# Constants and flags of a graph attention layer padded to 128 rows; masks placed inside the slot; first values before the last scores

**Trace summary.** The page is one execution under the profiler, slowest core; times in us unless marked ns, Lnnn a source line. Parts: engine busy times, 40 slices in busy tenths (PEclk is TensorE's granted clock), DMA queues, the critical chain, the costliest instruction groups (busy, mean ns, idle before and its releaser), DMA issues. The chain is left out here.

```text
span 2177.4 us, 47943 instructions
## 1 busy us (share of the span) xinstructions
PE 2047.9 (94%) x15864; PEld 1708.9 (78%) x15864; DVE 1096.0 (50%) x1937; ACT 1035.0 (48%) x1813; POOL 725.2 (33%) x617
## 2 busy tenths in 40 slices
PE   8999997799999999999999999999999999999997
PEld 5999996677777777777777777777777777777786
DVE  3433333455555555555555555555555545555532
ACT  3323232355455555555555555555555545455543
POOL 0323220033333333333333333333333333333334
PEclk9999998799999999999999999999999999999998
DMA  6132334444354435443444444444443444444322
GB/s 199 35 95 87 91 101 113 124 130 127 113 135 130 128 109 134 120 126 117 127 114 130 119 137 116 138 112 139 114 134 109 131 120 126 126 126 127 100 72 73
DMA packets 263777, 256.08 MB, mean 118 GB/s; under 512 B 78192, under 2 KB 194160, under 8 KB 263536
## 3 DMA queue, kind: packets, MB, share of 16 engines
q1 hardware_dynamic: 259072, 252.83, 41.5%
q10 hardware_dynamic: 4464, 0.02, 0.1%
HBM read 197.94 MB, written 54.79 MB: 116 GB/s over the span
## 5 line engine op out<-in xcount | busy, mean ns | idle before, releaser
L1567 PE MATMUL bank<-kx,xt_main 128*128 128x160 f32 x4096 | 691.2, 312 | 29.7 <-issue 29.4
L1567 PEld LDWEIGHTS bank<-kx,xt_main 128*128 128x128 f32 x4096 | 586.1, 193 | 73.5 <-issue 44.9
L1268 DVE TENSOR_TENSOR sc<-bank,masks 128x320 f32<-128x320 f32 x256 | 125.8, 492 | 712.8 <-PE bank L1568 712.8
L1376 POOL TENSOR_TENSOR res<-res,xk 128x512 f32<-128x512 f32 x128 | 163.5, 1277 | 879.5 <-ACT res L1418 879.5
L1428 ACT ACTIVATE kx<-low_banks 128x1280 f32<-128x1280 f32 (+3 forms) x268 | 317.9, 1186 | 182.8 <-PE low_banks L1547 182.7
L1580 PE MATMUL bank<-ws_h,xh_main 128*128 128x512 f32 x512 | 221.8, 433 | 52.4 <-DVE res L1294 52.3
L1547 PE MATMUL low_banks<-key_tile,a_rows 32*128 32x160 f32 (+3 forms) x4288 | 221.6, 321 | 17.6 <-DVE zc L1255 12.1
L1358 POOL TENSOR_TENSOR sc<-sc,mx 128x640 f32<-128x640 f32 x128 | 160.1, 1272 | 176.0 <-DVE mx L1280 175.9
L1423 ACT ACTIVATE zc<-low_banks 41x1280 fp32r<-41x1280 f32 (+2 forms) x67 | 79.3, 1184 | 265.3 <-PE low_banks L1545 265.3
L1580 PE MATMUL bank<-ws_h,xl_main 128*128 128x512 f32 x512 | 203.1, 397 | 0.0
L1580 PE MATMUL bank<-ws_l,xh_main 128*128 128x512 f32 x512 | 202.8, 396 | 0.0
(11 more groups left out here) (145 smaller groups left out, 3095.7 us busy)
## 6 DMA issues: line engine op xcount, KB each, us to landing
rows_main<-in_x SPq DMA_DIRECT2D x256, 128.0 KB, 4.6
xs<-in_x SPq DMA_DIRECT2D x64, 512.0 KB, 4.8
xk<-in_x SPq DMA_DIRECT2D x64, 512.0 KB, 3.9
res<-c_dram SPq DMA_DIRECT2D x64, 512.0 KB, 5.8
out<-res SPq DMA_DIRECT2D x128, 256.0 KB, 2.2
adj<-in_mask_BxSxSx_ik SPq DMA_DIRECT2D x32, 440.0 KB, 7.0
adj<-in_mask_BxSxSx_ik SPq DMA_DIRECT2D x128, 110.0 KB
vbd<-v_dram SPq DMA_DIRECT2D x768, 10.0 KB
```

Source lines behind the costliest of these rows:

```text
L1268: nc.vector.tensor_tensor(o[:, :, HU * hh:HU * hh + HU, d, :], s_bank(t, a).rearrange("p (b h m) -> p b h m", b=2, m=NG), masks[:, d, p.ri ...
L1376: pool.tensor_tensor(res[:, p.par, b, :], res[:, p.par, b, :], xk[:, p.par, b, :], ALU.add).then_inc(res_ready, 1)
L1567: mm = nc.tensor.matmul(dst, xt[:, j, p.ring + b, :], kx[:, t.par, j, :, :, w, :].rearrange("p r c m -> p c r m"), start=(j == 0), stop=False)
```

**Starting point.**

| | before |
|---|---|
| median of 3 runs | 2175.47 us |
| lowest, highest | 2175.24, 2191.92 us |
| profiled execution, its time | 2179.28 us |
| its span | 2177.4 us |
| TensorE busy | 2047.9 us (94%) |
| VectorE busy | 1096.0 us (50%) |
| ScalarE busy | 1035.0 us (48%) |
| GpSimd busy | 725.2 us (33%) |
| score matmuls L1567, 4096 records | 691.2 us, mean 312 ns |
| constants matmul L1568, 512 records | 175.4 us, mean 343 ns |
| granted TensorE clock, mean | 0.981 |

**Reference program.**

```python
H, NONGT, NEG = 16, 20, -9e15

def _gat_attention(self_feat, cond_adj, label_bias, Wq, bq, Wk, bk, Wout, bout):
    kv = self_feat[:, :ng]
    qh = (self_feat @ Wq.T + bq).reshape(B, N, H, dh)
    kh = (kv @ Wk.T + bk).reshape(B, ng, H, dh)
    aff = jnp.einsum('bnhd,bmhd->bnhm', qh, kh) * (1.0 / np.sqrt(dh))
    mask = cond_adj[:, :, None, :] > 0
    aff = jnp.where(mask, aff, NEG) + label_bias[:, :, None, :]
    w = jax.nn.softmax(aff, axis=-1)
    out_t = jnp.einsum('bnhm,bmf->bnhf', w, kv)
    out = jnp.einsum('bnhf,hgf->bnhg', out_t, Wout) + bout.reshape(H, F // H)
    return out.reshape(B, N, F)

def _forward(v, q, adj, ...):
    row_zero = v.sum(-1) == 0
    q_exp = jnp.where(row_zero[..., None], 0.0, q[:, None, :])
    self_feat = jnp.concatenate([v, q_exp], -1) @ W_self.T + b_self
    output = self_feat
    for d in range(2):
        A = adj_f if d == 0 else jnp.swapaxes(adj_f, 1, 2)
        A = A[:, :, :NONGT, :]
        output = output + _gat_attention(self_feat, A.sum(-1), A @ w_bias + b_bias,
                                         Wq[d], bq[d], Wk[d], bk[d], Wout[d], bout[d])
    return v + jax.nn.relu(output)
```

**Change tried.** The constants (`zc`), flags and the tiles that make them (`zl`, `nzm`) get 128 rows or columns in place of 41; the added ones hold zeros. The second direction's mask is turned into unused columns of a low bank, in the middle of each even slot, and both masks are placed there; the copy `m1s` and its semaphore go. On TensorE the first batch's values come before the youngest scores, not after them, and VectorE reads their result before it adds the masks to those scores.

```diff
--- before.py
+++ after.py
@@ -920,8 +920,8 @@
     kx = sb("kx", [P, 2, C, NQ, 2, WIN, NG], F32)
     zc = sb("zc", [P, 2, NQ, 2, WIN, NG], F32R)
     sc = sb("sc", [P, WIN, DIRS * HM], F32)
-    zl = sb("zl", [P, NO, ZR], F32)
-    nzm = sb("nzm", [P, WIN, ZR], BF16)
+    zl = sb("zl", [P, NO, P], F32)
+    nzm = sb("nzm", [P, WIN, P], BF16)
     wt = sb("wt", [P, 2, NW * P], F32)
     adj0 = sb("adj0", [P, EDGE * NG, L], I32)
     adj1 = sb("adj1", [EDGE * NG, N, L], I32)
@@ -933,7 +933,6 @@
     cn = sb("cn", [P, N], F32)
     mk = sb("mk", [P, N], F32)
     m0s = sb("m0s", [P, EDGE, NG], F32)
-    m1s = sb("m1s", [P, EDGE, NG], F32)
     m1r = sb("m1r", [EDGE * NG, N], F32)
     masks = sb("masks", [P, DIRS, WIN, NG], F32)
     mx = sb("mx", [P, 2, DIRS * H], F32)
@@ -973,7 +972,6 @@
     masked = sem("masked")
     m_done = [sem("m0_done"), sem("m1_done")]
     pe_m1 = sem("pe_m1")
-    m1_ready = sem("m1_ready")
     mask_set = sem("mask_set")
     pe_s = sem("pe_s")
     s_added = sem("s_added")
@@ -994,6 +992,7 @@
     res_ready = sem("res_ready")
 
     OUT, TURN = bank[6], bank[7]
+    MASK = low_banks[:, 0, 2 * UN:2 * UN + EDGE * NG]
 
     class Pair:
 
@@ -1212,8 +1211,8 @@
             nc.vector.tensor_scalar(nzf[:, p.ring:p.ring + 2], sums[:], 0.0, None, ALU.not_equal).then_inc(nz_ready, 1)
             spread = nzm[:].rearrange("p w z -> p (w z)")
             for o in (0, Q):
-                a = p.ring * (ZR + 1) + o
-                nc.vector.tensor_scalar(spread[:, a:a + ZR + 2:ZR + 1], sums[:], 0.0, None,
+                a = p.ring * (P + 1) + o
+                nc.vector.tensor_scalar(spread[:, a:a + P + 2:P + 1], sums[:], 0.0, None,
                                         ALU.not_equal).then_inc(nz_ready, 1)
 
         def shape_of(d):
@@ -1237,7 +1236,7 @@
             if d == 0:
 
                 if due(g):
-                    dve.wait_ge(mask_set, 4 * g)
+                    dve.wait_ge(mask_set, 2 * g)
                 o = m0s[:].rearrange("p b m -> p (b m)")
             else:
 
@@ -1263,7 +1262,7 @@
 
                 if p.back(4).real():
                     dve.wait_ge(wt_ready, 2 * (p.n - 4) + 2)
-                dve.wait_ge(mask_set, 2 * (p.n + 1))
+                dve.wait_ge(mask_set, 2 * (p.half + 1))
             o = sc[:, p.ring:p.ring + 2, :].rearrange("p b (h d m) -> p b h d m", d=DIRS, m=NG)
             nc.vector.tensor_tensor(
                 o[:, :, HU * hh:HU * hh + HU, d, :],
@@ -1324,12 +1323,12 @@
             g = edge_group(t if t.c % 2 == 0 else t.back(1))
             if has_edges(g):
                 count_and_weigh(g, t.c % 2)
+            if soft.real():
+                take_out(soft, 0)
             if t.real():
                 add_masks(t, 0)
             if has_edges(g):
                 total_and_mask(g, t.c % 2)
-            if soft.real():
-                take_out(soft, 0)
 
         dve.wait_ge(edge_consts, 32)
         slots(dve, slot, -2)
@@ -1420,7 +1419,7 @@
         def constants_high(t):
             act.wait_ge(pe_gen, STEPS * t.n + 1)
             lo, hi = window(t)
-            nc.scalar.activation(taken(zc[0:ZR, t.par], lo, hi), generated(0, ZR, lo, hi), ACT.Copy).then_inc(z_high, 1)
+            nc.scalar.activation(taken(zc[:, t.par], lo, hi), generated(0, P, lo, hi), ACT.Copy).then_inc(z_high, 1)
 
         def keys_out(t, j):
             act.wait_ge(pe_gen, STEPS * t.n + 2 + j)
@@ -1450,25 +1449,17 @@
 
         def flags_out(p):
             act.wait_ge(pe_e, p.n + 1)
-            nc.scalar.activation(flags[0:ZR, p.ring:p.ring + 2, :], TURN[0:ZR, 0:2 * N].rearrange("p (b n) -> p b n", b=2),
+            nc.scalar.activation(flags[:, p.ring:p.ring + 2, :], TURN[:, 0:2 * N].rearrange("p (b n) -> p b n", b=2),
                                  ACT.Copy).then_inc(e_out, 1)
 
-        def mask_out(g):
-            if due(g):
-                act.wait_ge(mask_set, 4 * g)
-            act.wait_ge(pe_m1, g + 1)
-            nc.scalar.activation(m1s[:].rearrange("p b m -> p (b m)"), TURN[:, 0:EDGE * NG], ACT.Copy).then_inc(m1_ready, 1)
-
-        def place_masks(t, p):
-
-            g = edge_group(t.back(1) if p.c % 2 == 0 else t.back(2))
-            o = 2 * (p.c % 2)
-            if p.back(4).real():
+        def place_masks(t):
+
+            if t.back(3).real():
                 act.wait_ge(s_added, scored(t, 3))
-            act.wait_ge(m_done[0], g + 1)
-            act.wait_ge(m1_ready, g + 1)
-            for d, m in enumerate((m0s, m1s)):
-                nc.scalar.activation(masks[:, d, p.ring:p.ring + 2, :], m[:, o:o + 2, :], ACT.Copy).then_inc(mask_set, 1)
+            act.wait_ge(m_done[0], t.half + 1)
+            act.wait_ge(pe_gen, STEPS * (t.n + 1) + 3)
+            for d, m in enumerate((m0s[:], MASK.rearrange("p (b m) -> p b m", b=EDGE))):
+                nc.scalar.activation(masks[:, d, t.ring:t.ring + EDGE, :], m, ACT.Copy).then_inc(mask_set, 1)
 
         def slot(t):
             soft, late, nxt = t.back(3), t.back(4), t.back(-1)
@@ -1483,8 +1474,6 @@
             if soft.real():
                 high(soft, 1)
                 exponentials(soft, 0)
-            if t.c % 2 == 0 and nxt.real():
-                place_masks(t, nxt)
             if late.real():
                 weights_out(late, 1, 1)
             if has_window(nxt):
@@ -1498,6 +1487,8 @@
                 scale_condition(soft, 1)
             if nxt.real():
                 row_sums(nxt)
+            if t.c % 2 == 0 and t.real():
+                place_masks(t)
             if has_window(nxt):
                 keys_out(nxt, 1)
             if soft.real():
@@ -1509,12 +1500,6 @@
                 flags_out(nxt)
             if has_window(nxt):
                 keys_out(nxt, 3)
-            if t.c % 2 == 1:
-                g = edge_group(t.back(1))
-                if has_edges(g):
-                    mask_out(g)
-                if nxt.real():
-                    place_masks(t, nxt)
 
         slots(act, slot, -2)
 
@@ -1542,7 +1527,7 @@
                     rhs = key_tile[s, t.par, c, lo * NG:hi * NG]
                     dst = slice(c * UN + lo * NG, c * UN + hi * NG)
                     if step == 0:
-                        mm = nc.tensor.matmul(low_banks[0:ZR, r, dst], zl[s, o, :], rhs, start=True, stop=True)
+                        mm = nc.tensor.matmul(low_banks[:, r, dst], zl[s, o, :], rhs, start=True, stop=True)
                     else:
                         mm = nc.tensor.matmul(low_banks[:, r, dst], a_rows[s, o, step - 1, :], rhs, start=True, stop=True)
             mm.then_inc(pe_gen, 1)
@@ -1565,7 +1550,7 @@
                     if opening and b == 0 and j == C - 1:
                         pe.wait_ge(gen_taken, C * t.n + C)
                     mm = nc.tensor.matmul(dst, xt[:, j, p.ring + b, :], kx[:, t.par, j, :, :, w, :].rearrange("p r c m -> p c r m"), start=(j == 0), stop=False)
-                mm = nc.tensor.matmul(dst, flags[0:ZR, p.ring + b, :], zc[0:ZR, t.par, :, :, w, :].rearrange("p r c m -> p c r m"), start=False, stop=True)
+                mm = nc.tensor.matmul(dst, flags[:, p.ring + b, :], zc[:, t.par, :, :, w, :].rearrange("p r c m -> p c r m"), start=False, stop=True)
             mm.then_inc(pe_s, 1)
 
         def self_features(p, b, chunks):
@@ -1606,13 +1591,15 @@
 
             pe.wait_ge(nz_ready, 3 * p.n + 3)
             for b in range(2):
-                mm = nc.tensor.matmul(TURN[0:ZR, b * N:b * N + N], nzm[:, p.ring + b, :], identity_b[:],
+                mm = nc.tensor.matmul(TURN[:, b * N:b * N + N], nzm[:, p.ring + b, :], identity_b[:],
                                       start=True, stop=True)
             mm.then_inc(pe_e, 1)
 
-        def turn_mask(g):
-            pe.wait_ge(m_done[1], g + 1)
-            nc.tensor.transpose(TURN[:, 0:EDGE * NG], m1r[:], identity[0:EDGE * NG, 0:EDGE * NG]).then_inc(pe_m1, 1)
+        def turn_mask(t):
+
+            pe.wait_ge(gen_taken, C * (t.n + 1) + 1)
+            pe.wait_ge(m_done[1], t.half + 1)
+            nc.tensor.transpose(MASK, m1r[:], identity[0:EDGE * NG, 0:EDGE * NG]).then_inc(pe_m1, 1)
 
         def slot(t):
             soft, late, nxt = t.back(3), t.back(4), t.back(-1)
@@ -1623,8 +1610,6 @@
             if late.real():
 
                 pe.wait_ge(e_out, t.n + 1 if t.real() else PAIRS)
-                g = edge_group(t.back(2) if t.c % 2 == 0 else t.back(3))
-                pe.wait_ge(m1_ready, g + 1 if has_edges(g) else EG)
                 turn_weights(late, 1, 0)
             if t.back(2).real():
                 scores(t, 2)
@@ -1636,6 +1621,8 @@
                 values(late, 1)
             if t.back(1).real():
                 scores(t, 1)
+            if t.c % 2 == 0 and t.real():
+                turn_mask(t)
             if has_window(nxt):
                 generate(nxt, 2)
             if soft.real():
@@ -1644,32 +1631,24 @@
                 self_features(soft, 0, range(2, C))
                 turn_weights(soft, 0, 1)
```

(20 more changed lines are left out.)

**Effect.** The edit saved 10.8% of the run time.

The changed kernel takes 1944.24 us (median of four runs, 1941.41 to 1952.48); the kernel before, on the same chip, 2179.97 us. The ratio is 0.892, with a 95% interval of 0.887 to 0.897. It is faster, inside the range that was given and 12 us above the forecast.

What follows compares the result with a forecast made beforehand. The prediction took TensorE, nearly always busy in the window loop, as the bound: 2175 - 173 (padding) + 5 (first step of the keys) - 75 (waits) = 1932 us, range 1865 to 2020, faster 0.93.

Steps and rivals of the forecast that it cites:

- The drain at the constants: TensorE's window loop: each 41-row constants matmul among 128-row scores costs 0.48 us, padded 0.08 to 0.11; 2.7 us a slot.
- The rival, that the constants' type (fp32r among fp32) was the cause: Score matmuls: the drain comes from the type, so padding frees nothing; part of the about 2235 us case, slower 0.03.
- the 0.38 us counted as saved: Saving at each of five constants matmuls per slot that do not stand before 32-row matmuls.
- the 0.10 us that this run was to lose: The run of eight score matmuls behind the constants lasts 1.35 us, 0.10 more than behind another 128-row matmul.
- the 0.27 us counted: Saving at each of three constants matmuls per slot before 32-row matmuls, which keep the way out.
- 168 us for the padding: Padding in 64 slots: 173 us gained at the constants, less 5 us given back by the keys' first step.
- the first step of the keys: Now 128 columns wide, it gives back about 0.07 us a slot, 5 us in all.
- The wait before the second self features: TensorE waits 18.5 us in 22 slots there; early values and the mask inside the slot should remove most waits.
- The rival way to a slower kernel: Values, before the last scores, wait about 1 us a slot for ScalarE's transposed weights; about 2235 us, slower 0.03.
- The 12.5 us behind the turned mask: TensorE's wait behind the turned mask, which early values and the mask inside the slot should mostly remove.
- 75 us in all: Counted gain from removing both waits, out of 1.4 us a slot, 90 us in 64 slots.
- A shorter slot brings the others nearer: VectorE and ScalarE, half busy, come nearer to the edge; nothing added to the time, range widened upward.

**Why the prediction was right in its total, and wrong in two of its steps.**

The prediction was 1932 us, faster, and 1944 us were measured. The main cause of the 236 us is the padding: each constants matmul of 41 rows had held up its 128-row neighbours on TensorE, and with 128 rows it no longer does. With the padding alone the kernel took 2055.66 us against 2180.88, 125 us less. On top of it the early values with the early read of OUT brought 44 us (2055.66 to 2011.81), and the masks' new place 68 us (2011.81 to 1944.24).

**The drain at the constants: right in kind, its size 2.7 us a slot in place of 2.41.** The prediction said that each constants matmul with 41 rows drains TensorE against its neighbours of 128 rows, and costs 0.48 us in place of about 0.1. In the trace after, the weight load of the constants runs ahead of its matmul, and the distance from one run of eight to the next fell from 1.45 to 1.16 us. The four pieces of a slot's scores took 2.41 us less, where 2.7 were forecast. The rival, that the constants' type (fp32r among fp32) was the cause, is out, as the type stayed. That the hold-up is a drain of the array is the prediction's reading; the traces show the distances and the weight load. The mis-sized term is the 0.38 us counted as saved at a constants matmul with a run of eight behind it: it was 0.29 (1.45 to 1.16) up to the next run, and of the 0.10 us that this run was to lose it keeps 0.04 (1.29 us, where a run behind other 128-row matmuls lasts 1.25). At a constants matmul ahead of 32-row ones the 0.27 us counted was 0.20 (from the run's start to the constants 1.18 us before, 0.98 after). With 72 rows in place of 128 the kernel took 1939.99 us, no longer than with 128, so it isn't the difference in rows as such. The Trainium skill, TensorEngine Tiling (Array Packing), Key Properties, says that a change of the tiling mode drains TensorE; under Available Configurations it lists a mode of 64 rows beside that of 128. Read so that 72 rows count as 128 and 41 as 64, both measurements agree with it.

**What the drain gave in time: less than its size, by itself.** The prediction put down 168 us for the padding; by itself it gave 125. The trace of that kernel has the wait for VectorE's read of OUT at 66.1 us (52.3 before), the stop at the loop's turn at 38.7 us (29.4), and a lower mean clock, 0.974 for 0.981. TensorE came sooner to results that did not come sooner. The account closes (an estimate from these figures): 2.41 us in 64 slots are 154 us, less 5 us for the first step of the keys (0.68 to 0.76 us a slot), 14 us of the longer wait and 9 us of the longer stop, 126 us. Both waits shrank below their old size when the order and the masks were changed too.

**The wait before the second self features: right.** It fell from 52.3 to 2.5 us, and the values did not wait for ScalarE: that wait is 3.7 us in the whole span, 3.5 before. The rival way to a slower kernel did not come.

**The 12.5 us behind the turned mask: the step that failed.** The prediction read the stop before the first score matmul as a wait behind the mask's transpose, and counted it away with the other wait, 75 us in all. The stop is at the turn of TensorE's loop, once in four slots, 13 times in every trace. It didn't go: it fell from 29.4 to 19.9 us. Its length hangs on when the last wait before the turn is passed. In the kernel before that was VectorE's read of OUT. With the read moved ahead it was the mask, which comes 4.2 us after the read (840.63 and 844.82 us at one turn with padding and order). So the new order alone lengthened the stop to 50.1 us, went with a mean clock of 0.965 and gave 25 us, not 50; with the padding too the stop was 59.2 us. Against that state, and not against the kernel before, the masks' new place is worth 68 us: 39 us of it are the stop (59.2 to 19.9). The half clock behind the long stops, where a run of eight took 2.50 us in place of 1.35, accounts for the rest of what the two traces differ by: in twelve iterations, 56 us shorter in all, the idle time fell by 37 us and the same matmuls took 19 us less, and 19 us is also what the half level cost by the clock records (an estimate). The traced spans differ by 59 us and the medians by 68, so the last 9 us lie in the spread of the runs (2004.33 to 2014.12 us with the masks as before, the traced one the fastest).

That the wait does it, and not the mask's own work, is shown: the changed kernel with nothing but a wait for the mask added at the end of the fourth slot, ahead of the turn, took 2011.71 us, and with the same wait at the end of the second slot, 1944.78 us. That the jump back is needed too is shown in the slower of these traces: at its 13 jumps the next matmul came 5.5 to 7.1 us after the mask, and after the same wait in the last iteration, where the loop is left, 0.96 us.

The total came out near in part by luck, because errors met: the padding gave less by itself (125 us, where 168 were counted), order and masks together more (112 us, where 75 were), and each made room for the other.

**A shorter slot brings the others nearer: no cost seen in the changed kernel.** With the padding alone the wait for VectorE did grow, by 14 us. In the changed kernel VectorE rose to 57% and ScalarE to 52% of the span; from 800 to 1400 us the only idle time of TensorE's matmuls in the list of waits is the stop at the turn.

**What to carry to other kernels.**

Read the distance between starts, not the length of a matmul, and look for weight loads that begin only with their own matmul; rows of zeros can cost less than a small matmul among large ones. Before a loop turns, have the engine's last wait passed well ahead of its last work: move late waits to the middle of a body. A wait at the end of a body cost some 5 us at each turn here (67 us in 13 turns, half clock included), and the same wait in the middle nothing. And when one wait is taken away, look at which wait is then the last: the padding gave 125 us, the new order 25 us by itself and 44 us on top of the padding, and the masks' place, last, 68 us. The order in which changes are made decides what each seems to be worth.

**What the runs showed of the hardware.**

The turn of the loop was not expected. TensorE's loop jumps back 13 times, and after each jump the first matmul of the next iteration comes some 5 us or more after the last result that TensorE's program waited for: 4.7 to 5.7 us after the mask with the new order alone, 5.2 to 6.6 us with padding and order, 5.5 to 7.1 us with the wait added ahead of the turn. After the read of OUT it is 4.7 to 6.7 us in the kernel before and 5.5 to 8.1 us in the changed kernel, where TensorE works on for all but 0.2 to 2.8 us of it. At the other such masks from slot 3 on, where the loop doesn't jump back, the next score matmul follows 1.0 us after the mask, without a gap. What happens in this time no trace here shows. The Trainium skill, Runtime: NRT & Kernel Launch, Instruction fetch mechanics, says that a taken branch whose target isn't in the fetched window must fetch it before execution goes on. The stops agree with it in kind, once at each jump back and not where the loop is entered or left; that it is this fetch was not tested.

After a stop the clock can be at its half level, a run of eight taking 2.50 us in place of 1.35. With the wait added ahead of the turn the 13 stops were 4.4 to 6.0 us, and behind each the run took 2.49 or 2.50 us. In the changed kernel two of 13 did (stops of 2.8 and 2.2 us), while behind two other stops of 2.2 us the run took 1.35 us; so the length of the stop alone does not decide it.
